# Splitting the late expert jobs 96 to 32, and moving the routing's inputs ahead of the layer norm

## The edit

Three things are changed together.

First, a further job takes one unit of up to 96 tokens (the wide one, columns 0 to 95) and one of up to 32 (the slim one, columns 96 to 127), where it took two of up to 64. An expert with 65 to 96 tokens asks for one slim unit, one with 97 to 160 for one wide, one with 161 to 192 for one of each, one with more for two wide. The number of further jobs is the larger of the number of wide and of slim units. The list of them is made in job 1 where it was made in job 0. The wide unit's products are issued as 64 and 32 columns.

Second, routing takes the logits from the transposed residual and from gate weights with their mean over the 512 rows taken off; the two largest are found on those, and only the difference of the two is scaled by the inverse deviation and goes through `Exp`. Transposes start without the layer norm, and `h` is formed after the choice.

Third, the three index tables are made by GpSimd at the end of the second part, in memory that outlives it; the PSUM tensor of the first two parts is shared; and the first of the second part's past projections (`first_past`) is issued at the end of the first part, ahead of its `If`.

```diff
+    WIDE, SLIM = 96, 32
+    MORE = 2 * SQ // (HALF + 1)
+    BLOCKS = 2
...
+    shares = [slice(0, WIDE), slice(WIDE, P)]
...
+            tables.gpsimd(pool)
...
-        @block.gpsimd
-        def _(pool):
-            pool.iota(iota[:], [[1, NE]], base=0, channel_multiplier=0,
...
         @block.scalar
         def _(act):
+            for n in range(2):
+                part = slice(2 * n, 2 * n + 2)
+                act.wait_ge(S["hT"], n + 1)
+                act.activation(ht[:, part], ht_ps[:, part], ACT.Copy).then_inc(S["hE"], 1)
             norm.scalar(act)
-            for m in range(QT):
-                act.wait_ge(S["nmax"], 1)
-                act.activation(prob[:, m], small[:, m * NE:(m + 1) * NE], ACT.Exp, bias=one[:, m, 0:1],
-                               accum_out=one[:, m, 1:2]).then_inc(S["p"], 1)
+            act.wait_ge(S["apart"], 1)
+            act.activation(one[:, :, 1], one[:, :, 0], ACT.Exp).then_inc(S["e2"], 1)
...
         def _(dve):
             link = Chain(dve, S["dv"])
-            norm.vector(dve, link)
-            dve.wait_ge(S["hT"], 1)
-            dve.tensor_copy(ht[:], ht_ps).then_inc(S["hE"], 1)
-            dve.wait_ge(S["iota"], 3)
+            dve.wait_ge(gate_in, 32)
+            dve.wait_ge(S["gw_sum"], 1)
+            dve.scalar_tensor_tensor(gwc[:], small[:, None, C_SUM:C_SUM + NE].to_broadcast([P, CT, NE]), -1.0 / D, gw[:],
+                                     ALU.mult, ALU.add).then_inc(S["gwc"], 1)
+            norm.scales(dve, link)
+            dve.wait_ge(tables.ready, 3)
...
-            keep_busy(4)
-            pe.wait_ge(norm.ready, QT)
-            transpose_tokens(pe, ht_ps, h, ident).then_inc(S["hT"], 1)
+            for n in range(2):
+                for t in range(2 * n, 2 * n + 2):
+                    for m in range(QT):
+                        last = pe.transpose(ht_ps[:, t, m * P:(m + 1) * P], xres[:, m, t * P:(t + 1) * P], ident[:])
+                last.then_inc(S["hT"], 1)
...
+            def thirds_of(job, weights):
+                wide, slim = weights[2 * (job % 2)], weights[2 * (job % 2) + 1]
+                return [(slice(0, HALF), wide), (slice(HALF, WIDE), wide), (slice(WIDE, P), slim)]
...
                 if i == 0:
                     pe.wait_ge(S["over"], 1)
-                    pe.matmul(small[0:VE, C_COUNT + 1:C_COUNT + 2], before[0:VE, 0:VE], over[:, 0:1], start=True,
-                              stop=True).then_inc(S["counted"], 1)
-                    pe.wait_ge(S["over"], 3)
...
-                    pe.wait_ge(S["extra"], 1)
+                if i == 1:
+                    pe.wait_ge(S["extra"], 2)
...
-                    first_product(job, halves_of(job, w1))
+                    first_product(job, thirds_of(job, w1))
...
-                    second_product(job, halves_of(job, w2))
+                    second_product(job, thirds_of(job, w2))
```

More of the change, by code:

```diff
@@ L97, in build @@
         w2_in = [sem(f"w2_in{b}") for b in range(2)]
[L98 to L103, removed]
+        with ExitStack() as psum:
+            bank = Buffers(nc, psum).ps("bank", [P, 8, D])
+            with ExitStack() as mem:
+                cross_attention(nc, Buffers(nc, mem), sem, a, bank, ident, ones, xres, wr, past, rk, past_ready, past_done)
+            with ExitStack() as late:
+                tables = Tables(Buffers(nc, late), sem)
+                with ExitStack() as mem:
+                    self_attention(nc, Buffers(nc, mem), sem, a, bank, tables, ident, ones, xres, wr, past, rk, past_ready,
+                                   past_done, w1_in, w2_in, gw, b1, gate_in)
+                psum.close()
+                with ExitStack() as mem:
+                    experts(nc, Buffers(nc, mem), sem, a, tables, ident, ones, xres, out, wr, past, rk, w1_in, w2_in, gw, b1, gate_in)
 class Buffers:
@@ L114, in ps, with __init__, gpsimd @@
         return self.mem.enter_context(self.nc.psum_tensor(name, shape, dt))
+class Tables:
+    def __init__(self, mem, sem):
+        self.iota = mem.sb("iota", [P, NE])
+        self.count_to = mem.sb("count_to", [P, P])
+        self.row_no = mem.sb("row_no", [P, 1])
+        self.ready = sem("tables")
+    def gpsimd(self, pool):
+        pool.iota(self.iota[:], [[1, NE]], base=0, channel_multiplier=0,
+                  allow_small_or_imprecise_dtypes=True).then_inc(self.ready, 1)
+        pool.iota(self.count_to[:], [[1, P]], base=0, channel_multiplier=0,
+                  allow_small_or_imprecise_dtypes=True).then_inc(self.ready, 1)
+        pool.iota(self.row_no[:], [[0, 1]], base=0, channel_multiplier=1,
+                  allow_small_or_imprecise_dtypes=True).then_inc(self.ready, 1)
 class Norm:
@@ L131, in vector, with scales @@
     def vector(self, dve, link):
+        self.scales(dve, link)
+        self.apply(dve)
+    def scales(self, dve, link):
         for t in range(QT):
@@ L157, in transpose_tokens, with cross_attention @@
     return last
-def cross_attention(nc, mem, sem, a, ident, ones, xres, wr, past, rk, past_ready):
+def cross_attention(nc, mem, sem, a, bank, ident, ones, xres, wr, past, rk, past_ready, past_done):
     xn = mem.sb("xn", [P, QT, D])
@@ L192, in cross_attention @@
     flag = mem.sb("flag", [1, 1], I32)
-    one = mem.ps("sc_one", [P, GP, SQ])
-    three = mem.ps("sc_three", [P, 2, HG - 1, GP, SQ])
-    acc = mem.ps("acc", [P, GP, SQ])
+    one = bank[:, 0].rearrange("p (g q) -> p g q", q=SQ)
+    three = bank[:, 1:7].rearrange("p (s j) (g q) -> p s j g q", s=2, q=SQ)
+    acc = bank[:, 7].rearrange("p (g q) -> p g q", q=SQ)
     top = probs[:, 1:3].rearrange("p s j g q -> p (s j g) q").rearrange("p (t h) q -> p t h q", h=HG)
     g_probs = probs[:, 0].rearrange("p j g q -> p (j g) q")[:, 0:HG]
-    four = three[:].rearrange("p s j g q -> p (s j) g q")[:, 0:HG, 0]
+    four = three.rearrange("p s j g q -> p (s j) g q")[:, 0:HG, 0]
     spare = three[:, 0, 0:2].rearrange("p j g q -> p (j g) q")
     vo_ps = [three[:, 0, 2]] + [three[:, 1, n] for n in range(HG - 1)]
-    proj = [one[:].rearrange("p g q -> p (g q)"), three[:, 0, 2].rearrange("p g q -> p (g q)")]
+    proj = [one.rearrange("p g q -> p (g q)"), three[:, 0, 2].rearrange("p g q -> p (g q)")]
     ok_ps = three[0:1, 1, 0, 0, 0:1]
@@ L355, in body @@
                     act.wait_ge(S["score"], 2 * tile + 1)
-                    act.activation(probs[:, u % SLOTS, 0], one[:], ACT.Exp, bias=bias[:, 0, at]).then_inc(S["exp"], 1)
+                    act.activation(probs[:, u % SLOTS, 0], one, ACT.Exp, bias=bias[:, 0, at]).then_inc(S["exp"], 1)
                     act.wait_ge(S["score"], 2 * tile + 2)
@@ L521, in _ @@
                     dve.wait_ge(S["pv"], PASSES * NT)
-                tail(dve.tensor_tensor(tok[:, part], acc[:] if n == PASSES - 1 else raw[:, n], tmp[:, part], ALU.mult))
+                tail(dve.tensor_tensor(tok[:, part], acc if n == PASSES - 1 else raw[:, n], tmp[:, part], ALU.mult))
             uniform()
@@ L667, in _, with first_past @@
             pe.matmul(ok_ps, sums[:, 3:4], ones[:, 0:1], start=True, stop=True).then_inc(S["oksum"], 1)
+            def first_past():
+                for c in range(CT):
+                    last = pe.matmul(one.rearrange("p g q -> p (g q)"), wr[:, c, 0:P], past[:, c, 0:D],
+                                     start=c == 0, stop=c == CT - 1)
+                return last
+            pe.wait_ge(past_ready, 48)
+            pe.wait_ge(S["okrow"], QT + 11)
+            first_past().then_inc(past_done, 1)
             pe.wait_ge(S["flag"], 1)
@@ L706, in _, with self_attention @@
                 project(range(CT), S["proj"])
-                pe.wait_ge(S["proj"], 2 * QT)
+                pe.wait_ge(S["norm"], 2 * PASSES + 2 + QT)
+                pe.wait_ge(past_done, 1)
+                first_past().then_inc(S["g_past"], 1)
+                pe.wait_ge(S["g_past"], 1)
             with pe.Else():
                 pe.nop()
-def self_attention(nc, mem, sem, a, ident, ones, xres, wr, past, rk, past_ready, w1_in, w2_in, gw, b1, gate_in):
+def self_attention(nc, mem, sem, a, bank, tables, ident, ones, xres, wr, past, rk, past_ready, past_done, w1_in, w2_in, gw, b1, gate_in):
     KT = NP * SP_ // P
@@ L1100, in _ @@
                 wait(pe, S["pev_dve"] if n % 2 else S["pev_act"], n // 2)
[L1101 to L1107, removed]
+                if n:
+                    for c in range(CT):
+                        if n % 2:
+                            lhs, rhs = past[:, c, k * P:(k + 1) * P], wrv[:, c]
+                        else:
+                            lhs, rhs = (wrk[:, c, (k % CT) * P:(k % CT + 1) * P],
+                                        past[:, c, (k // CT) * D:(k // CT + 1) * D])
+                        last = pe.matmul(slots[:, n % 2], lhs, rhs, start=c == 0, stop=c == CT - 1)
+                    last.then_inc(past_done, 1)
                 if n == AFTER_H:
@@ L1292, in _, with experts @@
             pe.nop().then_inc(S["left"], 1)
```

(178 more changed lines are left out.)

51 lines of the change are left out of this document (24 added, 27 removed).

## What the kernel has to compute

```python
x = x + xattn(ctx, ctx, layernorm(x), mask)            # 25088 keys, 16 heads
x = x + attn(layernorm(x), past_states)                # 256 own keys, 2 x 1024 past keys
h = layernorm(x)
logits = h @ gate_w.T                                   # 256 x 14
probs = softmax(logits)
top2_p, top2_i = top_k(probs, 2)
w = top2_p / maximum(top2_p.sum(-1, keepdims=True), 1e-10)
hh = gelu(einsum('nd,edf->nef', h, w1) + b1)            # 14 experts, 512 -> 1024
all_out = einsum('nef,efd->ned', hh, w2) + b2           # 1024 -> 512
out = x + clip(h + w[:, 0:1] * all_out[n, top2_i[:, 0]] + w[:, 1:2] * all_out[n, top2_i[:, 1]], -100, 100)
```

## Where the time went without the edit

| what | value |
|---|---|
| median of 3 runs | 1421.17 us (1420.61 to 1421.64) |
| time of the profiled execution | 1424.09 us |
| span of the profiled execution | 1422.2 us |
| TensorE busy, VectorE busy, ScalarE busy over the span | 93%, 74%, 72% |
| granted TensorE clock, mean | 0.984 |
| HBM read | 221.15 MB |
| loads from `in_w1` and `in_w2` in one job | 4 of 2048 KB |
| eight matmuls of the past projection (TensorE, start of the second part) | 3.60 us |
| longest wait of VectorE for the index tables, in routing | 5.9 us |

### One profiled run, no edit

How to read it: one execution, slowest core, us unless ns; L and a number is a source line. 1 busy time by engine, 2 the same in 40 slices (tenths; PEclk the granted TensorE clock), 3 DMA queues, 4 the chain that set the end, 5 groups by cost and what they waited for, 6 DMA issues and landing times. The chain is left out here.

```text
span 1422.2 us, 39424 instructions
## 1 busy us (share of the span) xinstructions
PE 1317.2 (93%) x15646; PEld 691.6 (49%) x15646; DVE 1051.3 (74%) x516; ACT 1027.5 (72%) x1468; POOL 23.3 (2%) x21
## 2 busy tenths in 40 slices
PE   4999999999999799999999999989999899799997
PEld 3555555555555455555555555545464554444443
DVE  4999999999999899999999999822524565421111
ACT  3999999999999799999999999601210773222222
POOL 2000000000000000000000000000200000000000
PEclk8999999999999999999999999999999999899999
DMA  7444444444444354444444444140100300999995
GB/s 258 143 150 140 151 151 140 151 151 140 151 150 142 113 153 150 140 152 151 140 151 151 140 151 150 51 172 30 32 0 0 120 2 2 336 344 397 400 395 215
DMA packets 104389, 222.50 MB, mean 156 GB/s; under 512 B 9726, under 2 KB 10238, under 8 KB 104332
## 3 DMA queue, kind: packets, MB, share of 16 engines
q1 hardware_dynamic: 104332, 221.71, 47.0%
HBM read 221.15 MB, written 0.52 MB: 156 GB/s over the span
## 5 line engine op out<-in xcount | busy, mean ns | idle before, releaser
L488 DVE TENSOR_TENSOR rk<-rk,probs 128x4096 f32<-128x4096 f32 x194 | 858.4, 4425 | 19.3 <-ACT probs L358 12.2
L358 ACT ACTIVATE probs<-sc_three,bias 128x1536 f32<-128x1536 f32 x392 | 607.6, 1550 | 0.0
L557 PE MATMUL sc_one<-qt,kt 32*128 32x256 f32 x1568 | 444.4, 402 | 51.7 <-ACT probs L356 45.7
L557 PE MATMUL sc_three<-qt,kt 32*128 32x256 f32 x4704 | 449.9, 402 | 0.0
L586 PE MATMUL acc<-probs,nat 128*32 128x256 f32 x6272 | 421.4, 386 | 6.1 <-DVE raw L505 6.1
L557 PEld LDWEIGHTS sc_one<-qt,kt 32*128 32x128 f32 x1568 | 261.6, 185 | 236.1 <-ACT probs L356 211.1
L356 ACT ACTIVATE probs<-sc_one,bias 128x512 f32<-128x512 f32 x392 | 272.2, 694 | 16.0 <-PE sc_three L557 10.9
L557 PEld LDWEIGHTS sc_three<-qt,kt 32*128 32x128 f32 x4704 | 277.3, 185 | 0.0
L586 PEld LDWEIGHTS acc<-probs,nat 128*32 128x32 f32 x6272 | 164.0, 109 | 205.0 <-issue 131.3
L866 ACT ACTIVATE rk<-b_bank,brk_c 128x512 f32<-128x512 f32 x16 | 11.0, 686 | 114.7 <-PE b_bank L1106 114.7
L367 ACT ACTIVATE x_junk<-msk 128x256 f32<-128x256 int32 x198 | 84.3, 426 | 0.0
(11 more groups left out here) (259 smaller groups left out, 898.3 us busy)
## 6 DMA issues: line engine op xcount, KB each, us to landing
kt<-in_ctx_k SPq DMA_DIRECT2D x196, 256.0 KB, 2.7
nat<-in_ctx_v SPq DMA_DIRECT2D x196, 256.0 KB, 3.1
w<-in_w SPq DMA_DIRECT2D x16, 2048.0 KB, 18.8
msk<-in_mask_c SPq DMA_DIRECT2D x66, 384.0 KB, 3.1
rk<-in_w SPq DMA_DIRECT2D x10, 2048.0 KB, 18.8
wr<-in_w SPq DMA_DIRECT2D x5, 2048.0 KB, 15.8
past<-in_w SPq DMA_DIRECT2D x5, 2048.0 KB, 18.9
past<-in_past_t SPq DMA_DIRECT2D x1, 2048.0 KB, 16.9
```

What stands on the lines that cost most here:

```text
L358: act.activation(probs[:, u % SLOTS, 1:HG], three[:, u % 2], ACT.Exp, bias=bias[:, 1, at]).then_inc(S["exp"], 1)
L488: dve.tensor_tensor(into, into, probs[:, u % SLOTS:u % SLOTS + 2], ALU.add).then_inc(S["den"], 1)
L557: return pe.matmul(out, keys[rows], qt[rows, of], start=True, stop=True, tile_position=(HD * j, 0))
```

## Measured

Change in run time: -0.9%.

| what | before | after |
|---|---|---|
| median of 4 runs | 1420.89 us (1419.75 to 1421.64) | 1406.62 us (1405.09 to 1411.09) |
| ratio of the times, 95% interval | | 0.991 (0.9893 to 0.9928) |
| span of the profiled execution | 1422.2 us | 1403.2 us |
| HBM read | 221.15 MB | 212.76 MB |

The change makes the kernel faster by about 0.9%, 14 us by the medians; the ratio is the time divided by that of the kernel before. What follows accounts for the 19.0, so some 5 us of it are a difference between executions and not the change. Only one further job is left: the group of the costliest that answers to the earlier trace rows, the copy of a job's result, ran eight times (busy, mean ns, idle before).

A forecast was written before the change was run, and what follows sets the result against it. The prediction took weight loading to bound the experts' part, TensorE close behind. From 1421.2 us it took 5.5 us for the loading hole and early projection and 21.1 us for one job's loading: about 1395 us, range 1390 to 1417 us.

The forecast's parts named there:

- one dropped job: Experts' part: two further jobs become one, so 21.1 us of weight loading go; held likeliest, at about 0.6.
- two further jobs: Experts' part: the unit split still leaves two extra jobs; 1416 us, chance about 0.27.
- One further job instead of two: Experts' part: units of 96 and 32 tokens let a single extra job suffice, saving 21.1 us; about 0.6.
- the case held likeliest: Routing counts: just two experts over 64 tokens, one with 129 to 160, one with 65 to 96; about 0.6.
- TensorE, ahead by routing's gain, doesn't become the limit: End of the experts' part: with 21.1 us of loading gone, TensorE still would not set the end.
- The gain besides the dropped job: Before and early in the experts' loading: closed loading gap plus earlier past projection, together some 5.5 us.
- The hole in loading: Experts' weight loads: DMA share of 0.83 in 20 us, buffers still held by job 0; about 3.5 us returned.
- The early past projection: Seam between the first two parts: issuing the first past projection sooner saves about half of 3.60 us.
- Routing shorter by 8 to 10 us, little of it at the end: Routing before the experts: index-table wait, norm and softmax leave the path, some 8 to 10 us; loading sets the end.

## Looking back

### Why the prediction was right and wrong

The forecast was 1395 us, by one dropped job (21.1 us) and 5.5 us for the rest; measured were 1406.62 us, 14 us less than before instead of 26. The direction and the range (1390 to 1417 us) held, the size did not. That the range held was in part luck: its upper part was there for two further jobs, not for one slow one.

**One further job instead of two: right.** That the counts of the routing allow it was only argued beforehand. The result copy ran eight times instead of nine, and 8.39 MB less were read from HBM. By the rule for the units, two jobs before and one after leave only the case held likeliest, one expert with 129 to 160 tokens and one with 65 to 96. No run shows why the tokens crowd so.

**"TensorE, ahead by routing's gain, doesn't become the limit": wrong, and this is the step that failed.** The sum had no term for the further job's own products, which amounts to pricing them like a pair job's, 7.02 us. With column tiles of 64, 32 and 32 they took 15.95 and 15.90 us, 17.8 us more together, and from 1359.6 us on TensorE alone set the end while the loads were over at 1370 us. With all four tiles 32 columns wide and nothing else changed, a product took 7.1 us and the kernel 1392.88 us, a ratio of 0.9802 to the kernel before where the change had 0.991. So the unequal tiles took back 14 to 15 us by the times (17 by the ends of the traces) of the 21.1 us of loading that the dropped job saved: that is the main cause of the measured size. The trace shows how: matmuls of 64 and of 32 columns took turns of about 1.0 us, where two of 64, or four of 32, ran side by side at some 0.44 us a round. The Trainium skill, TensorEngine Tiling (Array Packing), section Tiling Modes, says it in a sentence: "Changing tiling mode (not just tile) drains the TensorE". The trace agrees: the two widths hardly overlap, and an estimated 0.13 us is lost at each change on top.

**The gain besides the dropped job, 5.5 us: too small.** With the further jobs put back to two units of 64 and all else kept, the kernel took 1411.01 us against 1421.9 for the kernel before, a ratio of 0.9931: 10 to 11 us. By the traces it is 14.6. The forecast had two terms.

- The hole in loading was put at 3.5 us and measured about 5, with a DMA share of 1.04 in its place. Holding the share of 0.83 against 1.00 gives about the 3.5; held against 1.04, the share of full loading, the same 20 us give 4.0, and their 301 of 398 GB/s give 4.9.
- The early past projection was put at half of 3.60 us. The change moves the whole group that takes 3.60: its four matmuls in the code are eight in the trace. Putting it back alone moved everything behind it by 6.0 us in the trace, and the kernel took 1411.37 us, a ratio of 0.9927, which by the times is not clear of the change's 0.991. Without it TensorE was idle for 5.9 us at the seam between the first two parts, the granted clock was 0.50 from 932 to 936 us and 0.72 from 936 to 940, and the next eight matmuls took 5.91 instead of 3.70 us. The clock wasn't in the sum at all. How much of it is gained varies: in one of three traces with the early projection in place, that with all tiles of 32, the clock fell there too, to 0.83 from 930 to 940 us.

A third piece was not foreseen either: in the trace of the kernel before, the second part lost another 2.7 us, with a granted clock of 0.66 from 1105 to 1115 us; in the changed kernel it was 1.00 there, also with the projection put back. Whether a part of the change keeps it up or this one execution was slow there, no run tells; the piece stays open.

**Routing shorter by 8 to 10 us, little of it at the end: right.** From the start of the weight loads to the first gather it took 17.1 us instead of 24.9, so 7.8 less. The index tables were there in time: GpSimd made them at 1090 us, where the chain had waited for them until 1229 us. At the end it was worth the hole, about 5 us, and no more, since loading then ran at 398 GB/s without a gap. How much of it is routing and how much the tables, no run tells.

**What the parts are worth.** Of the 0.9% that the whole change gained, 0.7 remained with the split taken out. About three quarters of the measured gain is thus the earlier start and the closed hole. The split, the largest term of the forecast at 21.1 us, brought 3 to 4 us, which by the times isn't told from nothing; with all tiles of 32 it brings about 18 (a ratio of 0.9802 against 0.9931). So two errors of opposite sign stood in the sum: by the times some 5 us too little on the rest, and some 17 too much on the split.

### What to carry to other kernels

A job that is dropped is worth its loads only as long as the jobs that are left cost TensorE what they did; price the new products by rows of their own shape, and where no such row exists, keep the column tiles of a group of matmuls at one width, which here took 7.1 instead of 15.95 us for one product, with more matmuls. When a stream of loads runs without a gap, work ahead of it counts only by when the stream starts and by the holes it closes. At a seam between stages, look at the granted clock behind the wait and not only at the wait: work moved into it pays twice where it keeps the clock up, here 3.6 us of its own and 2.2 by the clock, in the two traces compared.

### What the runs showed of the hardware

- Column tiles of unequal width took turns on TensorE: 64, 32 and 32 columns took about 2.0 us for what four tiles of 32 did in about 0.89 (15.95 and 7.1 us for eight such groups).
- With 5.9 us of idle time at the seam TensorE's granted clock was 0.50 from 932 to 936 us, the lower of its two levels (1.2 of 2.4 GHz), and the eight matmuls behind it took 5.91 instead of 3.70 us. Shorter idle times at the same seam, with the early projection in place, ended either way: after 1.94 us (the changed kernel) and 2.19 us (two units of 64) the next eight took 3.67 us, the clock at 1.00; after 2.15 us (four tiles of 32, which differ only far later) they took 5.37 us, the clock was 0.83 from 930 to 940 us, and the loads started 2.4 us later.
